# A Mamba block beside an FP4 feed-forward: B and C made and copied earlier, C's stores split around B's rows, and work moved between the engines

**Profile.** The page is one execution under the profiler, slowest core; times in us unless marked ns, Lnnn a source line. Parts: engine busy times, 40 slices in busy tenths (PEclk is TensorE's granted clock), DMA queues, the critical chain, the costliest instruction groups (busy, mean ns, idle before and its releaser), DMA issues.

```text
span 86.0 us, 1544 instructions; the slowest of 8 cores (81.7 to 86.0 us)
## 1 busy us (share of the span) xinstructions
PE 70.2 (82%) x588; PEld 47.1 (55%) x588; DVE 72.1 (84%) x101; ACT 58.8 (68%) x99; POOL 59.9 (70%) x37
## 2 busy tenths in 40 slices
PE   2997696896849998989949997996769998974960
PEld 2344264441334466828708766841758897962860
DVE  0376499999699999999999827999987999999950
ACT  5014984989819999878789898653799999760000
POOL 5700026196995699992399999999999999945000
PEclk9999999999999999999999999999999999999999
DMA  0878990000127689756994000292000000000004
GB/s 19 224 160 185 288 420 19 0 0 0 31 63 204 235 207 311 96 134 241 386 396 198 6 0 0 74 307 107 8 0 0 0 0 8 0 0 0 0 0 122
DMA packets 6258, 9.56 MB, mean 111 GB/s; under 512 B 1510, under 2 KB 4556, under 8 KB 6124
## 3 DMA queue, kind: packets, MB, share of 16 engines
q1 hardware_dynamic: 6252, 9.48, 35.4%
HBM read 8.07 MB, written 1.41 MB: 110 GB/s over the span
## 4 chain that ended last, share of the span: by engine, by line
POOL 28%; DMA 28%; DVE 19%; SPq 11%; issue 9%; PE 2%; DVEq 0%; POOLq 0%
POOL dbx L706 22%; DMA b_rows<-bc_rows_dram 13%; DMA c_diag_dram<-bc_copies 7%; POOL fp_quotients L230 6%; DMA fp_values<-in_L_ffn_w_down 6%; DVE conv_x L507 4%; DVE hs L574 3%; DVE dbx L590 2%; SPq L312 2%; SPq L305 2%; DMA bc_rows_dram<-bc_copies 2%; PE misc_ps L897 2%; SPq L294 2%; DVE ffn_scale L229 2%; DVE u L544 2%
## 5 line engine op out<-in xcount | busy, mean ns | idle before, releaser
L706 POOL TENSOR_TENSOR dbx<-u,b_rows 128x1024 f32<-128x1024 f32 x14 | 35.7, 2584 | 4.7 <-DMA b_rows<-bc_rows_dram 4.7
L574 DVE TENSOR_TENSOR_SCAN hs<-dA_ps,dbx 128x512 f32<-128x512 f32 x30 | 34.9, 1205 | 3.4 <-ACT dA_ps L341 3.3
L341 ACT ACTIVATE dA_ps<-dt,A_col 128x510 f32<-128x510 f32 x30 | 20.5, 695 | 6.2 <-DVE hs L574 6.1
L742 PE MATMUL turn_ps<-ident,hs 128*128 128x128 f32 x112 | 16.1, 286 | 4.2 <-DVE hs L574 3.1
L742 PEld LDWEIGHTS turn_ps<-ident,hs 128*128 128x128 f32 x112 | 13.8, 195 | 8.9 <-DVE hs L574 6.8
L348 ACT COPY hT<-turn_ps 128x512 f32<-128x512 f32 x28 | 15.1, 593 | 1.2 <-PE turn_ps L742 0.9
L771 PE MATMUL misc_ps<-ident 128*128 128x512 f32 x20 | 9.4, 603 | 0.0
L230 POOL TENSOR_TENSOR fp_quotients<-fp_values,ffn_scale 128x1120 f32<-128x1120 f32 x1 | 2.1, 2099 | 8.6 <-DVE ffn_scale L228 8.6
L765 PE MATMUL y_ps<-hT,c_diag 128*32 128x128 f32 x224 | 7.5, 278 | 0.0
L788 PE MATMUL misc_ps<-ident 128*128 128x512 f32 x8 | 5.9, 883 | 1.5 <-POOL ident L669 1.5
L765 PEld LDWEIGHTS y_ps<-hT,c_diag 128*32 128x32 f32 x224 | 6.1, 141 | 0.7 <-issue 0.2
(11 more groups left out here) (137 smaller groups left out, 124.6 us busy)
## 6 DMA issues: line engine op xcount, KB each, us to landing
b_rows<-bc_rows_dram SPq DMA_DIRECT2D x10, 512.0 KB, 6.7
c_diag_dram<-c_diag SPq DMA_DIRECT2D x1, 1024.0 KB, 5.7
c_diag<-c_diag_dram SPq DMA_DIRECT2D x1, 768.0 KB, 12.1
x_sb<-in_L_attn_x SPq DMA_DIRECT2D x1, 256.0 KB, 2.8
in_nat<-in_L_attn_in_proj_w SPq DMA_DIRECT2D x1, 256.0 KB, 4.3
dtw_nat<-in_L_attn_dt_proj_w SPq DMA_DIRECT2D x1, 256.0 KB, 5.2
xp_nat<-in_L_attn_x_proj_w SPq DMA_DIRECT2D x1, 256.0 KB, 5.4
c_diag<-c_diag_dram SPq DMA_DIRECT2D x1, 256.0 KB, 6.4
```

The source lines that it names most:

```text
L341: act.activation(cols(dA_bank(m)[:, :]), cols(dt[:, half, :]), ACT.Exp, scale=A_col[:, half, s:s + 1]).then_inc(exp_done, 1)
L574: dve.tensor_tensor_scan(out=hs[n % 3][:, TOK * j:TOK * j + TOK], data0=dA_bank(m)[:, :], data1=dbx[n % 3][:, j, :], initial=0.0, op0=ALU. ...
L706: pool.tensor_tensor(dbx[n % 3][:, 2 * p:2 * p + 2, :], u[:, half, :].unsqueeze(1).broadcast_to([P, 2, TOK]), b_rows[:, SG * sg + 2 * p:SG ...
L742: last = pe.transpose(turn_ps[q % 2][:, o * P:o * P + P], cols[:, 4 * q + o, :], ident[:, :])
```

**Starting point.**

| what | before |
|---|---|
| median of 3 runs | 88.07 us (87.85 to 90.54) |
| the profiled execution's own time | 88.02 us |
| its span on the slowest core (core 1) | 86.0 us |
| spans of the eight cores | 81.7 to 86.0 us |
| Vector engine busy | 72.1 us (84%) |
| TensorE busy | 70.2 us (82%) |
| GpSimd busy | 59.9 us (70%) |
| ScalarE busy | 58.8 us (68%) |
| granted TensorE clock, all cores | 1.0 |
| chain that ended last, by engine | GpSimd 28%, DMA 28%, Vector engine 19%, SyncE's queue 11% |

**Reference program.**

```python
def mamba(x):                                      # x: (16, 256, 128), layer-normalized
    x_in, z = split(x @ in_proj_w.T)               # 256 channels each
    x_in = silu(causal_conv4(x_in) + conv_b)
    dbc = x_in @ x_proj_w.T                        # 256 of delta, 16 of B, 16 of C
    delta = softplus(dbc[..., :256] @ dt_proj_w.T + dt_proj_b)
    for t in tokens:                               # per channel, 16 states
        h = exp(delta * A) * h + delta * B * x_in
        y = sum(h * C over states) + D * x_in
    return (y * silu(z)) @ out_proj_w.T

def ffn(x):                                        # blocks of 16 quantized to FP4 and back, f32 arithmetic
    h = silu(q(x) @ q(w_gate).T) * (q(x) @ q(w_up).T)       # 352 wide
    return q(h) @ q(w_down).T

out = x + mamba(layernorm(x)) + ffn(layernorm(x))
```

**Patch.** TensorE makes B and C right behind the delta of half 0, ahead of half 1's; the Vector engine copies them ahead of u. ScalarE instead of the Vector engine copies the turned quantized x, and it makes the first two exponentials of step 1 ahead of the Silus and its table load; the products with up stand behind the second scan of step 1. SyncE stores two of C's diagonals ahead of the wait for B's store and two behind the loads of B's group 1, and each diagonal has a semaphore of its own. GpSimd makes D's diagonals behind its first products, gates C's rows ahead of step 6, and scales the hidden values between the two products of step 6. Empty lines of the diff are left out.

```diff
--- before.py
+++ after.py
@@ -193,7 +193,7 @@
         b_loaded = [[sem(f"b_loaded{s}_{p}") for p in range(PAIRS)] for s in range(NSG)]
         bc_stored = sem("bc_stored")
         c_rows_loaded = sem("c_rows_loaded")
-        c_stored = sem("c_stored")
+        c_stored = [sem(f"c_stored{sg}") for sg in range(NSG)]
         c_loaded = [sem(f"c_loaded{r}") for r in range(2)]
         exp_done = sem("exp_done")
         dbx_done = sem("dbx_done")
@@ -295,20 +295,27 @@
                                  ).then_inc(done[p], 16)
 
 
+            def store_c(sg):
+                s0 = STATES + SG * sg
+                sp.dma_start(c_diagonal(sg), bc_rows[s0:s0 + SG, :].rearrange("s (k o) -> s k o", o=OFFS)
+                             ).then_inc(c_stored[sg], 16)
             sp.wait_ge(moved["bc"], 1)
             sp.dma_start(bc_dram, bc_rows[:, :]).then_inc(bc_stored, 16)
+            sp.wait_ge(c_zeroed, 16)
+            store_c(0)
+            store_c(1)
             sp.wait_ge(bc_stored, 16)
             spread(b_rows[:, SG:2 * SG, :], SG, b_loaded[1])
-            sp.wait_ge(c_zeroed, 16)
-            for sg in range(NSG):
-                s0 = STATES + SG * sg
-                sp.dma_start(c_diagonal(sg), bc_rows[s0:s0 + SG, :].rearrange("s (k o) -> s k o", o=OFFS)
-                             ).then_inc(c_stored, 16)
-
+            store_c(2)
+            store_c(3)
             spread(b_rows[:, 2 * SG:3 * SG, :], 2 * SG, b_loaded[2])
-            sp.wait_ge(c_stored, 16 * NSG)
+            sp.wait_ge(c_stored[0], 16)
             sp.dma_start(c_diag[:, 0:1, :], c_dram[:, 0:1, :]).then_inc(c_loaded[0], 16)
             spread(b_rows[:, 3 * SG:4 * SG, :], 3 * SG, b_loaded[3])
+            for sg in range(1, NSG):
+                sp.wait_ge(c_stored[sg], 16)
             sp.dma_start(c_diag[:, 1:4, :], c_dram[:, 1:4, :]).then_inc(c_loaded[1], 16)
             spread(b_rows[:, 0:SG, :], 0, b_loaded[0])
             sp.wait_ge(dbx_done, PAIRS * NSG)
@@ -426,15 +433,19 @@
                 act.copy(yT[:, :], y_ps[half][:, :]).then_inc(yT_moved, 1)
 
             for n in range(STEPS):
-                expo(n, 0)
+                if n != 1:
+                    expo(n, 0)
                 if n == 6:
                     move_hq(0)
-                expo(n, 1)
+                if n != 1:
+                    expo(n, 1)
                 if n == 0:
-                    act.wait_ge(turned_ffn, 1)
-                    act.copy(gateT[:, :], gu_bank[:, 0:HID]).then_inc(moved_gu, 1)
+                    act.wait_ge(made["xqT"], 1)
+                    act.copy(xqT[:, :], turn_ps[0][:, :]).then_inc(moved["xqT"], 1)
                 if n == 6:
                     move_hq(1)
+                if n == 1:
+                    expo(n, 2)
                 if n > 0:
                     move_turned(n - 1, 0)
                     move_turned(n - 1, 1)
@@ -443,12 +454,17 @@
                     move_turned(n - 1, 3)
                 if n == 6:
                     move_hq(2)
-                expo(n, 2)
+                if n != 1:
+                    expo(n, 2)
                 if n == 7:
                     move_turned(n - 1, 2)
                     move_turned(n - 1, 3)
                 expo(n, 3)
                 if n == 0:
+                    act.wait_ge(turned_ffn, 1)
+                    act.copy(gateT[:, :], gu_bank[:, 0:HID]).then_inc(moved_gu, 1)
+                    expo(1, 0)
+                    expo(1, 1)
                     silus()
                 elif n == 4:
                     move_yT(0)
@@ -539,17 +555,13 @@
 
 
 
+            dve.wait_ge(made["bc"], 1)
+            dve.tensor_copy(bc_copies[:, :], y_ps[0][:, :]).then_inc(moved["bc"], 1)
             dve.wait_ge(dt_done, 1)
             dve.wait_ge(x_done, 2)
             dve.tensor_tensor(u[:, 0, :], dt[:, 0, :], x_in[:, 0, :], ALU.mult).then_inc(u_done[0], 1)
-            dve.wait_ge(made["bc"], 1)
-            dve.tensor_copy(bc_copies[:, :], y_ps[0][:, :]).then_inc(moved["bc"], 1)
             dve.wait_ge(qx_v, 8)
             by_block(dve, qx[:, :], qx[:, :], qx_scale).then_inc(qx_v, 1)
-
-            def move_x():
-                dve.wait_ge(made["xqT"], 1)
-                dve.tensor_copy(xqT[:, :], turn_ps[0][:, :]).then_inc(moved["xqT"], 1)
 
             def move_up():
                 dve.wait_ge(turned_ffn, 2)
@@ -617,9 +629,8 @@
                             last = dve.memset(seqs(y_ps[half][:, :])[:, :, 0:1], 0.0)
                         last.then_inc(dA_zeroed, 1)
                         first_dbx(SG - 1)
-                        move_x()
                     scan(n, j)
-                    if n == 0 and j == 0:
+                    if n == 0 and j == 2:
                         move_up()
                     if n == 5 and j == 3:
                         gate_0()
@@ -627,8 +638,11 @@
 
                         times_c(0)
                         times_c(1)
-                    if n == 1 and j % 2 == 1:
-                        largest_hid(j // 2)
+                    if n == 1 and j == 1:
+                        for t in range(TILES):
+                            times_up(t)
+                    if n == 1 and j >= 2:
+                        largest_hid(j - 2)
                     if n == 2 and j == 1:
                         dve.wait_ge(qh_v, 3)
                         dve.reciprocal(qh_rcp, h_scale).then_inc(qh_v, 1)
@@ -640,9 +654,6 @@
                     if n == 4 and j == 2:
                         dve.wait_ge(qh_v, 6)
                         step_off(dve, qh_f, powers[:, :]).then_inc(qh_v, 1)
-                if n == 0:
-                    for t in range(TILES):
-                        times_up(t)
                 if n == 1:
                     dve.wait_ge(qh_v, 2)
                     small_scale(dve, h_scale, qh_max).then_inc(qh_v, 1)
@@ -688,40 +699,48 @@
             pool.wait_ge(qw_p, 4)
             for c0, c1 in ((0, 3 * P), (3 * P, 6 * P), (6 * P, WQ)):
                 by_block(pool, ffn_q[:, c0:c1], ffn_q[:, c0:c1], w_scale[:, c0 // QBLK:c1 // QBLK]).then_inc(qw_p, 1)
-            pool.wait_ge(moved_small, 1)
-            for d in range(HALVES):
-                last = pool.tensor_scalar(D_diag[:, d, :], ident[:, :], D_col[:, d:d + 1], 1.0, ALU.mult, ALU.mult)
-            last.then_inc(D_ready, 1)
+            def make_D():
+                pool.wait_ge(moved_small, 1)
+                for d in range(HALVES):
+                    last = pool.tensor_scalar(D_diag[:, d, :], ident[:, :], D_col[:, d:d + 1], 1.0, ALU.mult, ALU.mult)
+                last.then_inc(D_ready, 1)
+            def gate_c():
+                pool.wait_ge(moved["z"], 2)
+                pool.wait_ge(c_rows_loaded, 16 * PAIRS)
+                pool.tensor_tensor(c_rows[:, 2:4, :], c_rows[:, 2:4, :], silu_z[:, 1, :].unsqueeze(1).broadcast_to([P, 2, TOK]),
+                                   ALU.mult).then_inc(c_gated, 1)
 
             def times_b(n):
 
                 half, sg = n // NSG, n % NSG
                 if n == 1 or n == NSG:
                     pool.wait_ge(u_done[half], 1)
+                if n == 6:
+                    gate_c()
                 for p in range(PAIRS):
                     if n <= NSG:
                         pool.wait_ge(b_loaded[sg][p], 16)
                     if n >= 3:
                         pool.wait_ge(scan_done, SG * (n - 3) + 2 * (p + 1))
+                    if n == 6 and p == 1:
+                        pool.wait_ge(qh_v, 7)
+                        by_block(pool, qh_f, qh_f, h_scale).then_inc(qh_p, 1)
                     pool.tensor_tensor(dbx[n % 3][:, 2 * p:2 * p + 2, :], u[:, half, :].unsqueeze(1).broadcast_to([P, 2, TOK]),
                                        b_rows[:, SG * sg + 2 * p:SG * sg + 2 * p + 2, :], ALU.mult).then_inc(dbx_done, 1)
 
             for n in range(1, STEPS):
                 times_b(n)
                 if n == 1:
+                    make_D()
                     pool.wait_ge(dt_done, 2)
                     pool.tensor_tensor(u[:, 1, :], dt[:, 1, :], x_in[:, 1, :], ALU.mult).then_inc(u_done[1], 1)
                 if n == 3:
                     pool.wait_ge(qh_v, 5)
                     pool.wait_ge(turned_down, 1)
                     by_block(pool, qh_f, hid_f, h_rcp).then_inc(qh_p, 1)
-                if n == 5:
-                    pool.wait_ge(qh_v, 7)
-                    by_block(pool, qh_f, qh_f, h_scale).then_inc(qh_p, 1)
-            pool.wait_ge(moved["z"], 2)
-            pool.wait_ge(c_rows_loaded, 16 * PAIRS)
-            pool.tensor_tensor(c_rows[:, 2:4, :], c_rows[:, 2:4, :], silu_z[:, 1, :].unsqueeze(1).broadcast_to([P, 2, TOK]),
-                               ALU.mult).then_inc(c_gated, 1)
             pool.wait_ge(multiplied, 2)
             pool.tensor_tensor(prod[:, 0, :], prod[:, 0, :], prod[:, 1, :], ALU.add).then_inc(added_p, 1)
 
@@ -836,11 +855,11 @@
             add_bc(1)
             pe.wait_ge(moved_deltaT, 1)
             add_delta(0, 1)
```

(4 more changed lines are left out.)

**Effect.** Slower: a run takes 3.0% more time than it did.

The kernel became slower: 90.56 us as the median (89.84 to 91.01), against 87.96 us before in the same session (87.67 to 90.54); the ratio is 1.0305, with a 95% interval of 1.019 to 1.042. All ratios here leave out runs in which one die was slower than the other, or which took over 1.5% longer than the fastest of their kernel. The profiled execution took 91.01 us, with a span of 88.9 us on its slowest core, core 7 (86.0 us before, on core 1).

The account below looks back on a forecast made before the run. It took GpSimd, fed by the loads of B's rows, as the bound; -1.2 us at the last scans and -2.25 us at the end summed to -3.4 us, of which 2.9 were kept: 85.2 us, range 83.7 to 87.4 us.

Parts of the forecast that it names:

- B's rows earlier, so GpSimd's 3.01 us wait for them goes: Loads of B's rows: the third group lands 3 us or more earlier, removing GpSimd's 3.01 us wait, -3.0 us.
- GpSimd 3.6 us ahead: GpSimd's products: -3.0 us from the wait gone and about -0.6 us from an earlier start, -3.6 us.
- only change place: D's diagonals on GpSimd: claimed only to change place, with no time put down for them.
- GpSimd's lead counted as won for the scans: Last scans: GpSimd's -3.6 us set against +2.4 us for the gating, net -1.2 us.
- The gating ahead of the last four products costs 2.4 us: Gating of C's rows, 2.42 us before, now ahead of GpSimd's last four products: +2.4 us.
- The gating gone from the end gives 2.25 us: End: two products with C's rows take 1.26 us without the gating beside them instead of 3.51 us, -2.25 us.
- ScalarE's reordering costs nothing: Start of ScalarE's Silus: about 1 us later, which the Vector engine covers with two scans.
- The other side: B's rows no earlier, scaling 4.8 us later, last scans 3 us late and more: 89.9 us; slower by over 2%: 0.06.

**Why the prediction was wrong.**

The prediction was 85.2 us, faster by 3%; the kernel took 90.56 us, slower by 3%.

**The main cause.** The change carries two costs in the second half of the kernel, and each alone is enough to make it slow. The first: the Vector engine's first rounding pass over the hidden values, which reads two tensors in SBUF, was kept out by GpSimd's four back-to-back products of u and B, and took 6.32 us instead of 2.59 us on the slowest core. The second: GpSimd's gating of C's rows now stands ahead of its last four products, for which the scans wait, and the gating and one product stand ahead of its scaling of the hidden values, for which ScalarE waits ahead of an exponential. With the first undone alone (GpSimd made to wait for the pass) the kernel took 90.16 us; with the second undone alone (gating and scaling in their old places), 90.58 us; with both undone, 86.25 us, where the kernel before took 88.47 us. A cost that hides another one makes every single experiment look like a denial.

**Step by step.**

- B's rows earlier, so GpSimd's 3.01 us wait for them goes: right. The store left at 20.50 us instead of 21.78 us, the load of the third group at 25.84 us instead of 32.35 us, and GpSimd had no gap ahead of the products of step 3. One reading was wrong: that only two of C's four stores stand ahead of B's second group. All four still stand ahead of the second load (B's group 2), and two of them now stand even ahead of the first. What went is the wait for all four stores ahead of the third group's load; one of them is waited for now. The early B and C alone, in the kernel before, gave a ratio of 0.977 in two of four runs; over all four the median was 0.9% under the kernel before.
- GpSimd 3.6 us ahead: too high. Its quotient of the hidden values began 2.64 us earlier on the slowest core (44.36 against 47.00 us). The first products began 0.31 us earlier and not 0.6 us, and D's diagonals did not "only change place": their 0.73 us had lain ahead of a wait for B's rows and now stood between products. Over all eight cores the median start of the quotient moved by 0.6 us only (44.5 to 43.9 us), since four of the cores had waited 0.7 us or less at that place.
- GpSimd's lead counted as won for the scans: this step failed first. The sum had -1.2 us at the last scans; measured, the first product with C's rows began 4.77 us later (78.47 against 73.70 us). Nothing was put down for what GpSimd's products do to a pass beside them. On the slowest core the pass started 3.64 us after the start of the run of four products before (53.19 less 49.55 us) and 4.60 us after it in the changed kernel (51.51 less 46.91 us). At the first point it got in at the next end of a product, at the second not before the run was over. The prediction had read that products with two operands in SBUF slow down beside GpSimd at the end of the kernel (3.51 against 1.26 us) and had not asked the same of the pass. The lead alone is not enough for it: with only the early B and C in the kernel before, the pass started 6.7 us into the run (median of the cores; 4.8 us in the changed kernel) and got in at the next end of a product on all eight cores. The rest of the change brings the Vector engine to the pass earlier; which part of it does, no run tells.
- The gating ahead of the last four products costs 2.4 us: the size was right, what it meant was not, and this step failed second. The sum set it against a lead of 3.6 us. Where the pass was protected and the scaling was in its old place, the gating ahead of step 6 cost 2.3 us of the whole kernel (88.55 against 86.25 us), as the scans of step 6 began right behind GpSimd's first product.
- The gating gone from the end gives 2.25 us: nearly right in the changed kernel, where the stretch from the first product with C's rows to the sum into the output shrank from 9.10 to 7.16 us, by 1.94 us. It isn't a gain of its own: with the pass protected and only the gating moved, the same stretch took 8.63 us, as the last exponential was not ready.
- ScalarE's reordering costs nothing: right where both costs were undone. With that reordering in place the ratio was then 0.977 (0.969 to 0.985), and nothing shows that it brought anything. But it is among the changes that may have moved the pass to the moment at which it was kept out, and the prediction did not ask that.
- The other side, in which B's rows come no earlier, the scaling comes 4.8 us later and the kernel takes 89.9 us: its second half came true without its first. B's rows did land earlier, and still, where the pass was protected, ScalarE waited 4.81 us for the scaled values and the scans stood for 3.65 us. The prediction named this and tied it to late B's rows; it needed only the gating. That the time named there is near the measured 90.56 us is luck: the late pass, the first cost, is not in it.

**The lock.** The Trainium skill, page "SBUF — State Buffer", section "Who interferes with whom", says that a Vector engine instruction with two SBUF inputs contends with a GpSimd instruction that reads SBUF, and that whoever has the shared ports first keeps them for the whole instruction. The trace agrees in this: the pass ended 1.49 us after GpSimd's last product, close to the 1.60 us that it takes with GpSimd waiting, while the scans, which read one operand from PSUM, took 1207 ns each in the changed kernel, against 1205 ns before. In its summary the page of the Trainium skill says that the second one to issue "fully blocks until the first finishes". By that the pass would have come in at the end of the product under way; on seven of the eight cores it did not, and here the measurement decides.

**TensorE's clock.** It followed from either cost. In the changed kernel TensorE had nothing to do for 5.50 us, since the scans stood, and its granted clock was at the 1.2 GHz level (0.51 as the mean from 62.2 to 69.0 us), against 1.0 before. The turns of the states took 1.97 us instead of 1.17 us, and the third scan of step 5 fell back by another 0.78 us. With the pass protected, TensorE waited 5.31 us for the scaled values instead, and its turns took 1.97 us again. The attempt to price the clock by itself failed: matmuls put into the gap kept it at 0.98 to 1.0, but they were too many and made the kernel take 92.72 us. What the clock cost in all is left open.

**What to carry to other kernels.**

Before an engine is made earlier, ask what it will then run beside: in the changed kernel GpSimd's lead was worth nothing while its back-to-back products kept a two-operand pass of the Vector engine waiting. One explicit wait of GpSimd at that place, together with the old order behind it, turned a ratio of 1.03 into one of 0.977. Where undoing a part of a change brings nothing, undo two before calling either harmless; a core on which one cost is absent by chance (82.2 us among cores of up to 88.2 us) can point to it. Work moved ahead of an engine's last inputs to a scan can be paid in full there, as the gating was, however much it frees at the end.

**What the runs showed of the hardware.**

That a waiting Vector engine instruction is not let in at the end of the GpSimd instruction under way was not expected. In five of the kernels GpSimd had no explicit wait for the pass: the kernel before, the changed one, and those with the gating and scaling put back, with TensorE kept busy, and with the early B and C alone. Their traces, eight cores each, hold 40 executions of the run of four products. The time counted is from the start of the run to the recorded start of the pass:

| the pass starts | cores | let in at the next end of a product | kept out longer |
|---|---|---|---|
| 3.6 to 4.1 us or 5.9 to 6.8 us into the run | 15 | 15 | 0 |
| 4.5 to 5.8 us into the run | 25 | 5 | 20 |

The 20 all came in only when the run was over, 9.4 us after its start, though one or two products had ended while they waited. In each of them GpSimd stood still for 0.47 us or more behind the run, so they don't tell what a longer run would do. In the changed kernel this is the difference between core 2 and the other seven. Core 2's pass and products, then core 7's:

```profile
47.48 8.41 POOL L731 TENSOR_TENSOR dbx<-u,b_rows 128x1024 f32<-128x1024 f32 x3
...
50.66 3.01 DVE L238 SCALAR_TENSOR_TENSOR fp_quotients<-powers,fp_quotients 128x1408 f32<-128x1408 bf16 x1
```

```profile
49.24 7.11 POOL L731 TENSOR_TENSOR dbx<-u,b_rows 128x1024 f32<-128x1024 f32 x3
...
51.51 6.32 DVE L238 SCALAR_TENSOR_TENSOR fp_quotients<-powers,fp_quotients 128x1408 f32<-128x1408 bf16 x1
```

The three products after the first took 8.41 us on core 2, with the pass among them, and 7.11 us on core 7, without. What decides at the end of a product is open: five passes came in from the same stretch of the run as the 20 that did not. That the pass, where it was not let in at the next end of a product, stayed out for the rest of the run is what the counts show; why is not.
